# Rotary tables built during the linear attention, and the final sum done tile by tile inside the last feed-forward half

## What was changed

The `con1` stage is no longer a stage of its own. VectorE makes the tables ahead of its part of `lin`; ScalarE does its part of each table between its evictions in `lin`, after evictions 10, 24, 32 and 40 of 56; GpSimd makes the index grids after the loads of `lin`. The scratch of the tables moves to buffers of an earlier stage, which the `wqkv` weights share, so the `wqkv` load is issued once the tables are done. The other weights are issued after the barrier that ends `lin`.

The transposes, sums, loads and stores of `fin` are issued inside the second half of the last `mlp`: tiles 0 to 7 between its hidden chunks, tiles 8 to 11 between the last output tiles, and tiles 12 to 15 (VectorE: 11 to 15) behind it. The residual tiles are loaded into the space of the rotary tables. Two barriers go. Left out of the diff below are the same reordering in the programs of ScalarE and SyncE and the names of semaphores.

```diff
         mm.then_inc(s.out, 1)
 
-def act_lin(k, s):
+def act_lin(k, s, con):
+    act_col1(k, con)
     n = 0
     for oc in range(2):
         for tc in range(4):
...
                 k.se.activation(dst[:, j, 512 * oc:512 * oc + ow], k.psB[:, n % 4, 0:ow],
                                 AF.Copy, bias=0.0).then_inc(s.ev, 1)
                 n += 1
+                if n in (10, 24, 32, 40):
+                    act_tab1(k, con, (10, 24, 32, 40).index(n))
 
 def dve_lin(k, s):
...
     g.iota(k.TGc[:, 128:256], pattern=[[0, 2], [1, 64]], base=0, channel_multiplier=0,
            allow_small_or_imprecise_dtypes=True)
     g.drain().then_inc(s.grid, 1)
-    pool_weights(k, k.s_wt, 0)
     g.wait_ge(s.msk, 1)
     g.iota(k.TGc, pattern=[[1, T]], base=0, channel_multiplier=0,
            allow_small_or_imprecise_dtypes=True).then_inc(s.grid, 1)
-
-def act_con1(k, s):
+    g.wait_ge(s.tab, 1)
+    pool_wqkv(k, k.s_wt, 0)
+
+def act_col1(k, s):
     e = k.se
     e.wait_ge(s.col, 1)
     e.activation(k.INVF, k.INVF, AF.Exp)
     e.activation(k.LNBc, k.LNBc, AF.Ln).then_inc(s.act, 1)
-    for i in range(4):
-        e.wait_ge(s.arg, 2 * i + 1)
-        e.activation(k.REDc, k.REDc, AF.Sin).then_inc(s.act, 1)
-        e.wait_ge(s.arg, 2 * i + 2)
-        e.activation(k.ARGc, k.ARGc, AF.Exp).then_inc(s.act, 1)
+
+def act_tab1(k, s, i):
+    e = k.se
+    e.wait_ge(s.arg, 2 * i + 1)
+    e.activation(k.REDc, k.REDc, AF.Sin).then_inc(s.act, 1)
+    e.wait_ge(s.arg, 2 * i + 2)
+    e.activation(k.ARGc, k.ARGc, AF.Exp).then_inc(s.act, 1)
 
 def dve_con1(k, s):
...
         v.drain()
         v.tensor_scalar(dst, RED, fm, None, op0=ALU.mult)
         v.drain()
-
+    v.drain().then_inc(s.tab, 1)
+
+def pool_wqkv(k, s, l):
+    w = k.h["wqkv"][l].rearrange("(a p) o -> p a o", p=128)
+    for c in range(3):
+        k.ge.dma_start(out=k.WQKV[:, :, 512 * c:512 * c + 512],
+                       in_=w[:, :, 512 * c:512 * c + 512]).then_inc(s.wq[c], 16)
 
 def pool_weights(k, s, l):
     g = k.ge
-    w = k.h["wqkv"][l].rearrange("(a p) o -> p a o", p=128)
-    for c in range(3):
-        g.dma_start(out=k.WQKV[:, :, 512 * c:512 * c + 512], in_=w[:, :, 512 * c:512 * c + 512]).then_inc(s.wq[c], 16)
     g.dma_start(out=k.WO1, in_=k.h["wo1"][l].rearrange("(a p) o -> p a o", p=128)).then_inc(s.wo, 16)
     for n in (44 * l, 44 * l + 1):
         pool_w1(k, s, n)
...
         pool_w1(k, s, n)
     if l == 0:
         g.wait_ge(m.gu, 88)
+        pool_wqkv(k, s, 1)
         pool_weights(k, s, 1)
         g.wait_ge(m.dm, 32)
         pool_w2(k, s, 1)
...
                     mm = t.matmul(k.psA[:, 2 * (st % 2) + ag, :], k.W1S[:, n % 4, ag, ic, :],
                                   k.XH[:, ic, c:c + 512], start=(ic == 0), stop=(ic == 7))
             mm.then_inc(s.gu, 1)
+        if l == 1 and h == 1 and hc >= 4 and hc % 2 == 0 and hc < 20:
+            pe_fin(k, k.s_fin, hc // 2 - 2)
 
 def pe_w2(k, s, wt, l, h):
...
             m = 32 * l + 16 * h + 8 * tc + ft
             if m >= 4:
                 t.wait_ge(s.dn, m - 3)
+            if m == 48:
+                t.wait_ge(k.s_fin.add, 8)
             for hc in range(22):
                 if tc == 0 and ft == 0:
                     if hc == 0:
...
                 mm = t.matmul(k.psB[:, m % 4, :], k.W2R[:, hc, 128 * ft:128 * ft + 128],
                               k.AH[:, hc, 512 * tc:512 * tc + 512], start=(hc == 0), stop=(hc == 21))
             mm.then_inc(s.dm, 1)
+            if m >= 57 and m % 2:
+                pe_fin(k, k.s_fin, 8 + (m - 57) // 2)
 
 def pe_mlp(k, s, wt, l):
...
             v.scalar_tensor_tensor(k.AH[:, hc, 512 * tc:512 * tc + 512], k.psA[:, 2 * (st % 2), :],
                                    k.B1AC[:, hc:hc + 1], k.GH[:, st % 2, :],
                                    op0=ALU.add, op1=ALU.mult).then_inc(s.ah, 1)
+            if l == 1 and h == 1 and tc and hc >= 5 and hc % 2 and hc < 21:
+                dve_fin(k, k.s_fin, (hc - 5) // 2)
         for m in range(32 * l + 16 * h, 32 * l + 16 * h + 16):
             tc, ft = m // 8 % 2, m % 8
             o = 2 + 1024 * h + 512 * tc
...
             v.wait_ge(s.dm, m + 1)
             v.scalar_tensor_tensor(x, k.psB[:, m % 4, :], k.B2C[:, ft:ft + 1], x,
                                    op0=ALU.add, op1=ALU.add).then_inc(s.dn, 1)
-
-def pe_fin(k, s):
-    for j in range(NT):
-        if j >= 4:
-            k.te.wait_ge(s.add, j - 3)
-        for ft in range(8):
-            mm = k.te.transpose(k.psA[:, j % 4, :].bitcast(BF16)[:, 128 * ft:128 * ft + 128],
-                                k.X[:, ft, 2 + 128 * j:130 + 128 * j], k.idb[:])
-        mm.then_inc(s.tp, 1)
+            if m >= 58 and m % 2 == 0:
+                dve_fin(k, k.s_fin, 8 + (m - 58) // 2)
+
+def fin_bank(k, j):
+    return (k.psB if j < 8 else k.psA)[:, j % 4, :].bitcast(BF16)
+
+def pe_fin(k, s, j):
+    t = k.te
+    t.wait_ge(k.s_mlp.dn, 48 if j < 8 else 56 if j < 12 else 64)
+    if j >= 4:
+        t.wait_ge(s.add, j - 3)
+    if j in (8, 9, 10, 11):
+        t.wait_ge(k.s_mlp.ah, 176)
+    for ft in range(8):
+        mm = t.transpose(fin_bank(k, j)[:, 128 * ft:128 * ft + 128], k.X[:, ft, 2 + 128 * j:130 + 128 * j], k.idb[:])
+    mm.then_inc(s.tp, 1)
+
+def sp_fin_load(k, s, j):
+    if j >= 4:
+        k.sy.wait_ge(s.st[j % 4], 16 * (j // 4 + 8))
+    k.sy.dma_start(out=k.XO[:, j % 4, :], in_=k.x1r[:, j, :]).then_inc(s.ld[j % 4], 16)
 
 def sp_fin(k, s):
     sy = k.sy
+    for j in range(4):
+        sp_fin_load(k, s, j)
     for j in range(NT):
-        if j >= 4:
-            sy.wait_ge(s.st[j % 4], 16 * (j // 4))
-        sy.dma_start(out=k.XO[:, j % 4, :], in_=k.x1r[:, j, :]).then_inc(s.ld[j % 4], 16)
-        if j >= 3:
-            sp_fin_store(k, s, j - 3)
-    for j in range(NT - 3, NT):
-        sp_fin_store(k, s, j)
+        sy.wait_ge(s.add, j + 1)
+        sy.dma_start(out=k.outr[:, j, :], in_=k.XO[:, j % 4, :]).then_inc(s.st[j % 4], 16)
+        if 2 <= j and j + 2 < NT:
+            sp_fin_load(k, s, j + 2)
     for b in range(4):
-        sy.wait_ge(s.st[b], 16 * 4)
-
-def sp_fin_store(k, s, j):
-    k.sy.wait_ge(s.add, j + 1)
-    k.sy.dma_start(out=k.outr[:, j, :], in_=k.XO[:, j % 4, :]).then_inc(s.st[j % 4], 16)
-
-def dve_fin(k, s):
-    for j in range(NT):
-        k.ve.wait_ge(s.ld[j % 4], 16 * (j // 4 + 5))
-        k.ve.wait_ge(s.tp, j + 1)
-        k.ve.tensor_tensor(k.XO[:, j % 4, :], k.XO[:, j % 4, :], k.psA[:, j % 4, :].bitcast(BF16),
-                           op=ALU.add).then_inc(s.add, 1)
+        sy.wait_ge(s.st[b], 16 * 12)
+
+def dve_fin(k, s, j):
+    k.ve.wait_ge(s.ld[j % 4], 16 * (j // 4 + 5))
+    k.ve.wait_ge(s.tp, j + 1)
+    k.ve.tensor_tensor(k.XO[:, j % 4, :], k.XO[:, j % 4, :], fin_bank(k, j), op=ALU.add).then_inc(s.add, 1)
 
 
...
     k.meet(t, 7)
     pe_lin(k, k.s_lin)
     k.meet(t, 8)
-    k.meet(t, 9)
     for l in range(2):
         pe_qkv1(k, k.s_qkv1, k.s_wt, l)
+        k.meet(t, 9 + 3 * l)
+        pe_loc(k, k.s_loc, l)
         k.meet(t, 10 + 3 * l)
-        pe_loc(k, k.s_loc, l)
-        k.meet(t, 11 + 3 * l)
         pe_mlp(k, k.s_mlp, k.s_wt, l)
-        k.meet(t, 12 + 3 * l)
-    pe_fin(k, k.s_fin)
+        if l == 0:
+            k.meet(t, 11)
+    for j in range(12, NT):
+        pe_fin(k, k.s_fin, j)
 
 def act_program(k):
...
     k.meet(v, 6)
     dve_ln(k, k.s_ln, 1)
     k.meet(v, 7)
+    dve_con1(k, k.s_con1)
     dve_lin(k, k.s_lin)
     k.meet(v, 8)
-    dve_con1(k, k.s_con1)
-    k.meet(v, 9)
     for l in range(2):
         dve_qkv1(k, k.s_qkv1, l)
+        k.meet(v, 9 + 3 * l)
+        dve_loc(k, k.s_loc, l)
         k.meet(v, 10 + 3 * l)
-        dve_loc(k, k.s_loc, l)
-        k.meet(v, 11 + 3 * l)
         dve_mlp(k, k.s_mlp, l)
-        k.meet(v, 12 + 3 * l)
-    dve_fin(k, k.s_fin)
+        if l == 0:
+            k.meet(v, 11)
+    for j in range(11, NT):
+        dve_fin(k, k.s_fin, j)
 
 def pool_program(k):
...
     k.meet(g, 6)
     k.meet(g, 7)
     pool_lin(k, k.s_lin)
+    pool_con1(k, k.s_con1)
     k.meet(g, 8)
-    pool_con1(k, k.s_con1)
-    k.meet(g, 9)
+    pool_weights(k, k.s_wt, 0)
     pool_w2(k, k.s_wt, 0)
     for l in range(2):
+        k.meet(g, 9 + 3 * l)
         k.meet(g, 10 + 3 * l)
-        k.meet(g, 11 + 3 * l)
         pool_mlp(k, k.s_wt, k.s_mlp, l)
-        k.meet(g, 12 + 3 * l)
+        if l == 0:
+            k.meet(g, 11)
 
 def sp_program(k):
...
     k.s_ffn = Ffn(k.tl, sem_group(k, "ffn_wg", 2), sem_group(k, "ffn_wd", 3),
                   *(k.sem(f"ffn_{n}") for n in Ffn._fields[3:]))
     k.s_lin = k.sems("lin", "wth wph wg mm ev mb mc out add")
-    k.s_con1 = k.sems("con1", "col grid msk act arg")
+    k.s_con1 = k.sems("con1", "col grid msk act arg tab")
     k.s_wt = Weights(tuple(k.sem(f"wqkv{i}") for i in range(3)), k.sem("wo1"),
                      tuple(k.sem(f"w1_{i}") for i in range(4)), k.sem("w2"))
     k.s_qkv1 = k.sems("qkv1", "col pj qe rt iv rp pv ve")
```

(33 more changed lines are left out.)

## The computation

```python
xn = _layernorm(x, axis=-1)
x = x + _L1_attn_ref(xn, ...) + _L1_ffn_ref(xn, ...)

def _L1_attn_ref(x, W_theta, W_phi, W_g):            # linear attention, no softmax
    theta_x, phi_x, fun_g_x = x @ W_theta.T, x @ W_phi.T, x @ W_g.T
    att = einsum('bnl,bml->bnm', theta_x, phi_x) / sqrt(1024)
    return einsum('bnm,bmo->bno', att, fun_g_x)

def _L1_ffn_ref(x, ...):                             # two layers
    for l in range(2):
        q, k, v = split(shift_token(x) @ wqkv[l])    # 8 heads of 64
        q, k = rotary_xpos(l2norm(q) * qs, l2norm(k) * ks)
        x = x + local_attention(q, k, v) @ wo[l]     # window 512
        h = layernorm(shift_token(x)) * lg + lb
        a, g = split(h @ w1[l] + b1, 2)
        x = x + (a * gelu(g)) @ w2[l] + b2           # hidden 2730, padded to 2816
    return x

def rotary_xpos(q, k):                               # the four rotary tables
    freqs = t[:, None] * inv_freq[None, :]
    scale = base ** ((t - n // 2) / 256)
    q = q * cos(freqs) * scale + rotate_half(q) * sin(freqs) * scale
    k = k * cos(freqs) / scale + rotate_half(k) * sin(freqs) / scale
```

## The kernel as it stood

| what | value |
|---|---|
| time, median of 3 runs | 4372.0 us (4356.21 to 4525.34) |
| the profiled execution's own time | 4359.72 us |
| its span on the slowest core | 4358.2 us |
| spans of the 8 cores | 4314.3 to 4358.2 us |
| TensorE (PE) busy | 3390.2 us, 78% of the span |
| VectorE (DVE) busy | 2153.1 us, 49% |
| ScalarE (ACT) busy | 1729.3 us, 40% |
| GpSimd (POOL) busy | 346.4 us, 8% |
| DMA | 295.43 MB, mean 68 GB/s |
| chain that ended last, by engine | PE 57%, DVE 12%, ACT 9%, issue 8%, DMA 7% |

### Its profile

One profiled execution on the slowest core, in us unless ns is written; L12 is line 12 of the kernel. 1 busy time (PEld: TensorE's weight loads), 2 busy tenths in 40 slices (PEclk: granted clock), 3 DMA queues, 4 the chain that ended last, 5 costly groups with the idle time before them and its releaser, 6 DMA issues.

```text
span 4358.2 us, 53408 instructions; the slowest of 8 cores (4314.3 to 4358.2 us)
## 1 busy us (share of the span) xinstructions
PE 3390.2 (78%) x17549; PEld 1433.8 (33%) x17784; DVE 2153.1 (49%) x3027; ACT 1729.3 (40%) x2620; POOL 346.4 (8%) x219
## 2 busy tenths in 40 slices
PE   1977888889954788789561688879996788799993
PEld 1422222222211333344320244434442345344441
DVE  6676767665542488841315567721121667621212
ACT  3755667676640233310411566441110655520110
POOL 1011111111101012110000000000000000000000
PEclk8956757655557899999785878889998977899996
DMA  3332333333204410022425200023244000042314
GB/s 89 57 102 90 108 108 120 111 118 109 95 22 119 142 59 20 22 76 102 121 69 124 54 1 1 7 48 63 39 77 74 1 1 1 10 69 39 63 25 154
DMA packets 143343, 295.43 MB, mean 68 GB/s; under 512 B 13672, under 2 KB 79464, under 8 KB 138728
## 3 DMA queue, kind: packets, MB, share of 16 engines
q1 hardware_dynamic: 111704, 217.56, 15.6%
q0 software_dynamic: 31376, 74.46, 10.2%
HBM read 292.10 MB, written 68.94 MB: 83 GB/s over the span
## 4 chain that ended last, share of the span: by engine, by line
PE 57%; DVE 12%; ACT 9%; issue 8%; DMA 7%; DVEq 4%; ACTq 2%; SPq 1%; POOLq 1%; POOL 0%; another core or an unknown queue 0%; PEldq 0%
PE psA L1695 14%; PE psB L1716 7%; PE psB L739 5%; PE psA L718 5%; PE psB L742 4%; PE psA L1066 4%; DMA x_s<-ARENA 4%; PE psB L1583 2%; DVEq L1169 2%; PE psB L1239 2%; PE psA L1549 2%; ACT ARENA L823 1%; PE psA L722 1%; DMA out<-ARENA 1%; DVE stats L1635 1%
## 5 line engine op out<-in xcount | busy, mean ns | idle before, releaser
L823 ACT ACTIVATE ARENA<-psA 128x1024 bf16<-128x1024 f32 (+3 forms) x640 | 558.9, 895 | 330.5 <-PE psA L718 172.7
L1695 PE MATMUL psA<-QBUF,ARENA 128*128 128x512 bf16 x2758 | 609.0, 380 | 24.0 <-DVE ARENA L1830 20.9
L1695 PEld LDWEIGHTS psA<-QBUF,ARENA 128*128 128x128 bf16 x2816 | 276.4, 98 | 356.8 <-issue 27.5
L1039 PE MATMUL psA<-ARENA 128*128 128x512 bf16 (+1 forms) x1503 | 321.8, 366 | 91.0 <-DVE QBUF L1139 82.5
L739 PE MATMUL psB<-ARENA 128*64 128x512 bf16 (+3 forms) x1280 | 332.3, 516 | 62.3 <-ACT ARENA L797 50.3
L1830 DVE SCALAR_TENSOR_TENSOR ARENA<-psA,B1AC,ARENA 128x512 bf16<-128x512 f32 x176 | 131.9, 751 | 494.4 <-ACT ARENA L1782 494.4
L1782 ACT ACTIVATE ARENA<-psA,B1GC 128x512 bf16<-128x512 f32 x176 | 120.8, 687 | 633.5 <-PE psA L1695 633.5
L718 PE MATMUL psA<-ARENA 33*128 33x512 bf16 (+3 forms) x1280 | 313.3, 485 | 40.8 <-ACT ARENA L823 31.8
L742 PE MATMUL psB<-ARENA,ONESL 128*64 128x512 bf16 (+3 forms) x1280 | 326.9, 508 | 0.0
L1716 PE MATMUL psB<-ARENA 128*128 128x512 bf16 x1380 | 303.1, 379 | 1.5
L1609 ACT ACTIVATE ARENA<-psA,stats 128x640 bf16<-128x640 f32 (+4 forms) x256 | 186.3, 728 | 191.8 <-DVE stats L1635 185.6
(11 more groups left out here) (300 smaller groups left out, 5057.2 us busy)
## 6 DMA issues: line engine op xcount, KB each, us to landing
ARENA<-w POOLq DMA_DIRECT2D x88, 512.0 KB, 5.2
QBUF<-wfp SPq DMA_DIRECT2D x34, 1024.0 KB, 8.6
ARENA<-x_s SPq DMA_DIRECT2D x48, 512.0 KB, 4.8
ARENA<-qr_s SPq DMA_DIRECT2D x136, 128.0 KB, 2.6
wq_s<-ARENA SPq DMA_DIRECT2D x34, 512.0 KB, 2.6
ARENA<-x_in SPq DMA_DIRECT2D x32, 512.0 KB, 5.6
x_s<-ARENA SPq DMA_DIRECT2D x32, 512.0 KB, 5.4
ARENA<-w POOLq DMA_DIRECT2D x2, 5632.0 KB, 32.1
```

The costliest lines, as they stand in the source:

```text
L823: e.activation(k.U0[:, i % 4, :, off:512], k.psA[:, b:b + 2, off:512], AF.Exp).then_inc(s.ex, 1)
L1039: mm = t.matmul(k.psA[:, 2 * (n % 2) + kind, 0:w], k.XQF[:, ic, 128 * j:128 * j + 128], k.WF[:, g % 2, kind, ic, 0:w], start=(ic == 0), st ...
L1695: mm = t.matmul(k.psA[:, 2 * (st % 2) + ag, :], k.W1S[:, n % 4, ag, ic, :], k.XH[:, ic, c:c + 512], start=(ic == 0), stop=(ic == 7))
```

## Measured

New time over old: 0.9737, so faster.

The changed kernel took 4254.39 us (median of 4 runs, 4241.32 to 4411.26) against 4368.84 us before. The ratio is 0.9737, 95% interval 0.9698 to 0.9777: 2.6% faster, 114.5 us by the medians. The profiled execution took 4254.08 us, its slowest core 4252.3 us, against 4359.72 and 4358.2 us before. Executions in which the cores of one die showed a lower granted clock and a longer time are in these two medians and in the range of 4241.32 to 4411.26 us, but in no ratio, range or other time from here on, so that some ratios rest on few runs.

The account below looks back on a forecast made before the run. The prediction saw two stretches where TensorE idles while the chain runs through other engines; hiding them gives 64 + 49 = 113 us, from 4360 to 4372 us to about 4255 us, range 4225 to 4295.

Parts of the forecast that it names:

- 64 us gained at the tables: Between linear attention and first projection: about 80 us taken away, 16 us given back, 64 us net.
- 49 at the final sum: Last stage, 84.8 us: 60 us taken away, 11 us added by 12 tiles of transposes, net about 49 us.
- The tables' stage goes, about 80 us.: Linear attention's last store to first projection matmul: of 92.6 us, 12 us estimated left, so about 80 us go.
- ScalarE's turns between evictions give 16 us back, 4 for each table.: Linear attention: ScalarE holds each table 6.4 us, TensorE needs an eviction each 1.75 us; 4 us per table, 16 in all.
- 12 us remain for barrier, column loads and start.: Between linear attention and first projection: barrier, column loads and start stay, estimated at 12 us of the 92.6.
- 25 us of tail remain, 60 go.: Kernel's end: only tiles 11 to 15 left, five partly overlapping sums and stores, about 25 us; 60 us go.
- The transposes cost 0.9 us for each tile, 11 us.: Last feed-forward: 12 tiles of transposes enter a stream bound by TensorE, 14.1/16 = 0.9 us each, 11 us in all.
- The strongest way to a time of 4330 us: Evictions and tables block each other, 50 us; lower clock in projections and feed-forward, 40 us; within 2% had chance 0.12.

## Afterwards

### Why the prediction was right, and which terms were not

The main cause of the 114.5 us: two stretches in which TensorE stood idle while the chain ran through other engines were laid under matmuls. With the final sum moved alone, the tail fell from 85.6 to 18.0 us and the kernel took 4292 to 4314 us; with the tables moved alone, linear attention and tables fell from 273.4 to 216.7 us and it took 4316 to 4318 us. The kernel before took 4356 to 4372 us in the first timing, and of the other stages the untouched ones stayed where they were to within their scatter.

The forecast was 4255 us, from 64 us gained at the tables and 49 at the final sum, and 4254.39 was measured. The mechanism was right; that closeness is luck in part, since the first term was too large by about as much as the second was too small.

- *The tables' stage goes, about 80 us.* Right: between the last store of the linear attention and the first projection matmul lay 81.0 us before and 0.4 us after. The working took 2427.1 us for that first matmul; it is the first one on the chain, and the stage's first matmul came at 2415.5 us.
- *ScalarE's turns between evictions give 16 us back, 4 for each table.* Too small: the matmuls that the turns interrupt grew from 69.4 to 93.4 us, 24 us. On the slowest core 19.2 us are TensorE's waits for evictions, and 3.2 us come from matmuls behind the waits, at a granted clock of 0.5. The estimate had left out that the first table could come late. GpSimd's drain behind the two small grids waited 17.7 us, until the last weight load issued before it had landed. With the grids issued ahead of the loads, the drain took 0.6 us, the waits fell to 12.3 us, those matmuls to 85.4 us and the linear attention from 217.1 to 208.6 us: 16.0 us given back, as estimated, once the tables begin in time.
- *12 us remain for barrier, column loads and start.* Mis-sized by about 4 us. The last column load took 13.9 us to land, not 6.9, since the weights were being loaded at the same time, and the chain's first projection matmuls come 18.5 us after the stage's first matmul instead of 11.6. The stage's medians (376.6 before, 380.9 after) scatter with the granted clock; read at 0.80, first projection and local attention took 378.7 us before, 382.5 after and 373.4 with the columns loaded early, an estimate from a line through the eight cores of each trace.
- *25 us of tail remain, 60 go.* Mis-sized: 18.5 remain, 67.1 go. Only two loads are left on the chain, of 5.5 and 4.2 us.
- *The transposes cost 0.9 us for each tile, 11 us.* Mis-sized by two: 0.45 us each, 5.0 us for the 11 tiles that stand in the stream. The duration was read from the old last stage, in which TensorE was busy for 14 of 85 us and the granted clock was 0.53; between the matmuls it is 1.00. Those are about the two levels of TensorE's clock, 1.2 and 2.4 GHz. The Trainium skill ("TensorE: Matmul & The Clock Gate", section "What's actually happening") gives an idle array the lower level; the trace agrees, with 14 us of work in 85 us at 0.53.

Together: 56.3 us by the linear attention less 3.8 for the late columns, so 52.5 instead of 64 at the tables, and 62.1 instead of 49 at the end: 114.6 by stages where the forecast had 113.

The strongest way to a time of 4330 us that the prediction named did not come: evictions and tables that block each other for 50 us, and a lower granted clock in the projections and the feed-forward. The linear attention's matmuls grew by 24 us, not 50. The granted clock of the first projection and local attention was 0.812 before and 0.811 after by the medians of the cores, and the feed-forward's matrices without transposes in them kept their times (in the first layer's second half 151.9 us for the first matrix, and 76.0 us for the second matrix of its first half). The lower clock came where it was not looked for, in the linear attention behind TensorE's new waits.

The profile of before held what was needed for the sum: the two idle stretches and the small slack of TensorE. It could not show the drain's wait, since there the grids stood behind a barrier with no load of GpSimd's under way, and the drain took 0.6 us.

### What to carry to other kernels

A stage in which the busiest engine is idle can be laid under a stream that keeps that engine busy, if its inputs are ready in time. What it costs there is its own time on that engine, as with the transposes (5.0 us for eleven tiles), and the waits where another engine's turn is longer than the stream's slack: the tables, at 18.2 us for each against 14 us of matmuls between them, still cost 16 us when they began in time. Read the duration of moved TensorE work at the clock of the place where it will run, and compare the same stage of two kernels at equal granted clock: here that turned medians that scattered by 6 to 7 us into estimates that agree to half a microsecond. When work moves ahead of a barrier, look at what its queue holds there: a drain or a small load that cost little alone waits behind the bulk loads beside it.

### What the runs showed of the hardware

GpSimd's drain waited for the DMA loads that GpSimd had issued before it. In the kernel after it ended at 2150.91 us; the last weight load had been issued at 2131.91 us and landed 18.8 us later, at 2150.7. With the column loads beside it that load took 20.5 us, from 2133.40 to 2153.9, and the drain ended at 2154.1. Issued ahead of the loads, the drain took 0.6 us.

A load of 1 KB on SyncE's queue took 13.9 us to land while GpSimd's weight loads of 1024, twice 512 and 5632 KB were under way; before the change it took 6.9 us beside the 5632 KB alone, and at the start of the linear attention, beside loads of twice 512 and 2048 KB, 5.7 us. The same load for the second layer, with no weight load under way, took 1.7 us. The Trainium skill ("DMA: Bandwidth & Descriptors", section "Queues, rings and completion order") says that each DMA engine takes turns between its queues, a packet at a time, so a small load shares the engines with a bulk one. The trace agrees that a bulk load on another queue delays a small one, with 1.7 us against 5.7 to 13.9 us; that they take turns by the packet no run here shows.
